# Gated layer of a twelve-layer kernel: values of two groups in one product, gate times values formed ahead of the root, two halves of query weights, weight turns behind the chain

### Which function is being tuned?

```python
q, k, v = rope(hs @ Wq.T), rope(hs @ Wk.T), hs @ Wv.T     # 32, 8, 8 heads of D = 128
dt = softplus(hs @ Win.T + dt_bias); g = dt * -exp(A_log_bias)
G = cumsum(g) within chunks of 128
y = (scores * decay) @ (v * dt)  +  (q * exp(G)) @ state of the chunk before
y = y / sqrt(mean(y * y, -1) + eps) * gnorm_w
y = y * (gate * sigmoid(gate))                             # gate = hs @ Wg.T
out = y.reshape(B, L, H * D) @ Wo.T
```

### What was edited?

Values of an even group and of the one after it are formed in one product of 256 columns in the even group's steps, and the odd group takes its half from a new tile. VectorE multiplies gate, gnorm weight and values while the sums of squares run, and afterwards multiplies that by the root; GpSimd's product of root and gate is gone. The sums of squares stand between the two halves of the queries, and ScalarE does the decay ahead of the root. Query weights have two buffers, taken in turn. Weight splits stand at other places in the engines' lists, and those of the following feed-forward layer (w_l2f) move from ahead of the layer to behind it. Cut to its core:

```diff
@@ -417,8 +419,9 @@
         wlb = pair(wA, 5120, 1, DIM)
         wqkv = {k: pair(wC, 0, KT, c["wide"]) for k, c in SOFTMAX.items()}
         wo = {k: pair(wC, 2 * KT * c["wide"], KT, DIM) for k, c in SOFTMAX.items()}
-        wq1 = pair(wC, 0, KT, DIM)
-        wkv1 = pair(wC, 4096, KT, 256)
+        wq1 = (pair(wC, 0, KT, DIM), pair(wA, 0, KT, DIM))
+        wk1 = pair(wA, 5120, KT, P)
+        wv1 = pair(wC, 4096, KT, 2 * P)
         wg1 = pair(wC, 6144, KT, DIM)
         wo1 = pair(wC, 10240, GH, DIM)
         fhl = wC[:, 14336:16384].rearrange("p (s c h t) -> p s c h t", s=2, c=TT, h=GH)
...
+        def of_heads(g, part):
+            return dram["w_l1a_kv"][g, :, :].rearrange("p (k a n) -> p a k n", k=KT, a=2)[:, part]
+        def key_chunk(g):
+            return of_heads(g, 0), "split", wk1[0][:, :, :], wk1[1][:, :, :]
+        def value_chunk(g):
+            at = slice(g % 2 * P, (g % 2 + 1) * P)
+            return of_heads(g, 1), "split", wv1[0][:, :, at], wv1[1][:, :, at]
+        def wide_chunks(what, g, pr):
+            h, l = (v.rearrange("p k n -> p (k n)") for v in pr)
+            src = dram["w_l1a_" + what]
+            return [(src[g, :, c:c + 512], "split", h[:, c:c + 512], l[:, c:c + 512]) for c in range(0, 2048, 512)]
+        def staged(slot, ch):
+            st = stage[:, slot, :]
...
-                for c in range(0, cols, 512):
-                    res.append((src[g, :, c:c + 512], "split",
-                                h[:, c:c + 512], l[:, c:c + 512]))
-            return res
+            gate = wide_chunks("g", g, wg1)
+            return wide_chunks("q", g, wq1[g % 2]) + [value_chunk(g + 1), gate[0], key_chunk(g)] + gate[1:] + wide_chunks("o", g, wo1)
         CHUNKS = {
             "l0a": chunks_of("w_l0a", wqkv["l0a"]) + chunks_of("wo_l0a", wo["l0a"]) + bias_chunks("b_l0a", bias_attn),
             "b1f": bias_chunks("b_l1f", bias_l1f),
-            "g0": group_chunks(0),
+            "g0": wide_chunks("q", 0, wq1[0]) + [value_chunk(0), value_chunk(1)] + wide_chunks("g", 0, wg1) + wide_chunks("o", 0, wo1),
             "b2a": bias_chunks("b_l2a", bias_attn),
+            "k0": [key_chunk(0)],
+            "b2f": bias_chunks("b_l2f", bias_l2f),
+            "loop": group_chunks(1),
             "l2f": chunks_of("w_l2f", w2f) + chunks_of("la_l2f", wla) + chunks_of("lb_l2f", wlb),
-            "next": group_chunks(1)[:10],
...
-        LOADS_L2A = (0, 3, 5, 7, 9, 11, 13, 16)
+        WREADY = {1: "l0a", 3: "b1f", 6: "l2f", 7: "l2a", 9: "l3f", 10: "l3a"}
+        LOADS_L2F = (0, 3, 5, 6, 6, 6, 6, 6)
...
@@ -771,28 +790,26 @@
                 newton(3, n)
                 straight("b2a", n, n + 1)
             E.need_layer("res", 2)
-            straight("l2f")
+            straight("k0")
+            straight("b2f")
             L = 4
-            def tail(step):
+            def rests(step):
                 E.to(L, step)
-                E.need("rs", 2)
-                E.need("gt", 2)
-                E.sig(pool.tensor_tensor(lrs, lrs, lsg, ALU.mult), "tt")
                 for c in range(TT):
                     E.need("fh", c + 1)
                     E.sig(pool.tensor_tensor(fcol(1, c), lrs[:, c * 512:(c + 1) * 512], f32(fcol(0, c)), ALU.subtract), "fl")
-            def group(g, i):
+            def group(g):
                 def main(b):
                     E.to(L, g * BATCH + b)
                     if b == 0:
                         pool.wait_ge(S["gready"], 3)
-                        if i is not None:
+                        if g:
                             E.need("dex", 0)
                         E.link(pool.tensor_copy(gs_, GG[:, :, g * GH:(g + 1) * GH]))
@@ -802,34 +819,38 @@
...
+                def weights(i, step, name, k, *chunks):
+                    if 0 <= i < GROUPS - 1:
+                        E.to(L, step)
+                        E.need(name, k)
+                        for c in chunks:
+                            group_split(E, pool, i, c)
                 for b in range(BATCH):
+                    step = g * BATCH + b
                     main(b)
+                    if b == 0:
+                        weights(g - 1, step - 1, "pg", 1, 7, 9)
+                    if b == 1:
+                        weights(g - 1, step - 2, "out", 2, 11, 13)
+                    if b == 2 and g:
+                        weights(g, step - 3, "pq", 1, 1, 3)
+                    if b == 2 and not g:
+                        weights(g, step - 2, "pq", 1, 1, 3)
+                    if step:
+                        rests(step - 1)
                     if b == BATCH - 1:
-                        nextw(b, at, at + 4, "pq", 1)
-                    if b or i is not None:
-                        tail(g * BATCH + (b - 1))
-                    if b == 0 and i is not None:
-                        nextw(-1, 0, 4, "out", 2)
-                nextw(3, at + 4, at + 6, "pk", 1)
-                nextw(3, at + 6, at + 10, "pg", 1)
-            group(0, None)
-            for g in range(1, GROUPS):
-                group(g, g - 1)
-            tail(GROUPS * BATCH - 1)
+                        weights(g, step, "pg", 1, 5)
+            for g in range(GROUPS):
+                group(g)
+            rests(GROUPS * BATCH - 1)
             newton(5, 0)
-            straight("b2f")
             E.need_layer("res", 4)
             for n in range(1, 8):
                 newton(5 + n // 4, n % 4)
+                straight("l2f", LOADS_L2F[n - 1], LOADS_L2F[n])
                 straight("l2a", LOADS_L2A[n - 1], LOADS_L2A[n])
             E.to(7, BATCH - 1)
             E.need("qkv", 6)
...
@@ -1068,7 +1089,7 @@
                         E.to(l, g * BATCH + b)
                         E.need("pg", 1)
-                        E.need("tt", 0)
+                        E.need("ff", 0)
                         for j in range(2):
                             E.sig(act.activation(gview(j), PS[:, 3 + j, :].rearrange("p (h c i) -> p h c i", h=2, c=TT),
                                                  ACT.Exp, scale=-1.0), "ge")
@@ -1082,9 +1103,9 @@
                             E.sig(act.activation(lsq[:, c * 512:(c + 1) * 512], PS[:, 6 + c, :], ACT.Square), "sq")
                     for b in range(BATCH):
+                        decay(b)
                         if b or not first_group:
                             norm(g * BATCH + (b - 1))
-                        decay(b)
                         if b or not first_group:
                             his(g * BATCH + (b - 1))
                         gate(b)
...
@@ -1423,12 +1444,22 @@
                 dve.wait_ge(S["gstore"], 16)
+                def scaled(step):
+                    E.to(l, step)
+                    E.need("gt", 2)
+                    for c in range(TT):
+                        E.need("sq", c + 1)
+                        z = lsg[:, c * 512:(c + 1) * 512]
+                        E.sig(dve.scalar_tensor_tensor(z, PS[:, 6 + c, :], gcol, z, ALU.mult, ALU.mult), "zz")
                 def finish(step):
                     E.to(l, step)
-                    E.need("tt", 1)
                     for c in range(TT):
-                        E.sig(dve.scalar_tensor_tensor(lrs[:, c * 512:(c + 1) * 512], PS[:, 6 + c, :], gcol,
-                                                       lrs[:, c * 512:(c + 1) * 512], ALU.mult, ALU.mult), "ff")
+                        E.need("rs", c + 1)
+                        E.need("zz", c + 1)
+                        at = slice(c * 512, (c + 1) * 512)
+                        E.sig(dve.tensor_tensor(lrs[:, at], lrs[:, at], lsg[:, at], ALU.mult), "ff")
                 def res(step, b):
                     E.to(l, step)
...
-                        E.sig(dve.tensor_copy(lv, PS[:, 2, 256:512]), "rk")
+                        ins = rope(lk, PS[:, 2:3, 0:SEQ], 1)
+                        if g % 2 == 0:
+                            E.link(ins)
+                            both = PS[:, 5, :].rearrange("p (t a d) -> p a t d", t=TT, a=2)
+                            dve.tensor_copy(lv.rearrange("p (t d) -> p t d", t=TT), both[:, 0])
+                            ins = dve.tensor_copy(lvs[:, b, :].rearrange("p (t d) -> p t d", t=TT), both[:, 1])
+                        E.sig(ins, "rk")
                     def gate(b):
...
@@ -1486,29 +1522,31 @@
                                                                ALU.mult, ALU.mult)
                             E.sig(ins, "mm")
-                    at = 0 if i is None else 4
+                    def weights(i, *chunks):
+                        if 0 <= i < GROUPS - 1:
+                            for c in chunks:
+                                group_split(E, dve, i, c)
                     for b in range(BATCH):
+                        step = g * BATCH + b
                         queries(b)
-                        if b == BATCH - 1:
-                            group_split(E, dve, i, at + 1)
+                        if step:
```

(139 more changed lines are left out.)

### What does the profiler show before the change?

One profiled execution on the slowest core, in us unless ns is written; L12 is line 12 of the kernel. 1 busy time (PEld: TensorE's weight loads), 2 busy tenths in 40 slices (PEclk: granted clock), 3 DMA queues, 4 the chain that ended last, 5 costly groups with the idle time before them and its releaser, 6 DMA issues.

```text
span 2272.2 us, 35166 instructions
## 1 busy us (share of the span) xinstructions
PE 2015.7 (89%) x13686; PEld 1601.6 (70%) x13686; DVE 1349.7 (59%) x2653; ACT 1030.7 (45%) x1835; POOL 798.2 (35%) x1019
## 2 busy tenths in 40 slices
PE   4777898785999999999999999958899979899997
PEld 4655675674788888888888888837677747677765
DVE  4478765456566666666666666644656634756653
ACT  2323344441455555555555555534355534344442
POOL 5629996572133333333333333346000125100001
PEclk9867997895999999999999999989999979989998
DMA  3100000111111111211111212112000011000001
GB/s 96 34 1 2 1 2 2 45 42 33 31 47 56 47 57 47 56 47 57 47 57 47 56 47 56 47 37 61 1 2 2 23 35 47 1 2 2 2 2 38
DMA packets 40436, 74.69 MB, mean 33 GB/s; under 512 B 4912, under 2 KB 5552, under 8 KB 40272
## 3 DMA queue, kind: packets, MB, share of 16 engines
q1 hardware_dynamic: 29248, 54.01, 7.6%
q10 hardware_dynamic: 10544, 17.83, 3.2%
q0 software_dynamic: 480, 0.60, 0.1%
HBM read 69.80 MB, written 2.23 MB: 32 GB/s over the span
## 4 chain that ended last, share of the span: by engine, by line
PE 69%; DVE 14%; issue 5%; POOL 5%; ACT 5%; DMA 1%; ACTq 1%; SPq 0%; DVEq 0%; POOLq 0%
PE PS L1562 43%; PE PS L1791 4%; PE PS L1773 3%; PE PS L1905 3%; PE PS L1681 2%; PE PS L1755 2%; ACT fa L937 2%; PE PS L1737 2%; PE PS L1849 2%; DVE small L1243 2%; DVE fa L1447 1%; ACTq L990 1%; PE PS L1912 1%; PE PS L1915 1%; PE PS L1913 1%
## 5 line engine op out<-in xcount | busy, mean ns | idle before, releaser
L1562 PE MATMUL PS<-wC,xT 128*128 128x256 f32 (+3 forms) x1968 | 322.3, 319 | 7.8 <-DVE xT L1337 4.5
L1562 PEld LDWEIGHTS PS<-wC,xT 128*128 128x128 f32 x1968 | 278.7, 197 | 33.8 <-issue 10.1
L937 ACT ACTIVATE fa<-PS 128x384 f32<-128x384 f32 (+1 forms) x384 | 181.0, 525 | 217.5 <-PE PS L1758 217.3
L1243 DVE TENSOR_REDUCE small<-PS 128x3 f32<-128x384 f32 (+1 forms) x384 | 213.3, 598 | 100.1 <-PE PS L1737 97.3
L615 POOL CAST wC<-stage 128x512 fp32r<-128x512 f32 x110 | 69.0, 627 | 463.9 <-PE PS L1562 352.5
L1562 PE MATMUL PS<-xT,wC 128*128 128x256 f32 x1728 | 229.7, 292 | 1.9 <-DMA scratch_G<-fa 1.9
L1562 PE MATMUL PS<-rt,wC 128*128 128x256 f32 x1728 | 228.3, 290 | 0.0
L1562 PEld LDWEIGHTS PS<-xT,wC 128*128 128x128 f32 x1728 | 214.5, 193 | 16.7 <-issue 12.9
L1562 PEld LDWEIGHTS PS<-rt,wC 128*128 128x128 f32 x1728 | 212.5, 191 | 15.3 <-issue 15.3
L1562 PE MATMUL PS<-wC 128*128 128x512 f32 x768 | 192.1, 406 | 23.2 <-POOL wC L785 23.2
L1562 PEld LDWEIGHTS PS<-wC 128*128 128x128 f32 x768 | 144.8, 189 | 70.5 <-issue 41.4
(11 more groups left out here) (264 smaller groups left out, 3984.1 us busy)
## 6 DMA issues: line engine op xcount, KB each, us to landing
fa<-scratch_G ACTq DMA_DIRECT2D x66, 256.0 KB, 4.2
stage<-in_w_l1a_q SPq DMA_DIRECT2D x36, 256.0 KB, 3.1
stage<-in_w_l1a_g SPq DMA_DIRECT2D x36, 256.0 KB, 3.2
stage<-in_w_l1a_o SPq DMA_DIRECT2D x32, 256.0 KB, 3.0
stage<-in_w_l1a_kv SPq DMA_DIRECT2D x18, 256.0 KB, 3.0
stage<-in_w_l2a SPq DMA_DIRECT2D x12, 256.0 KB, 2.8
stage<-in_w_l3a SPq DMA_DIRECT2D x12, 256.0 KB, 2.7
x<-in_x SPq DMA_DIRECT2D x4, 512.0 KB, 8.6
```

The source lines that it names most:

```text
L937: E.sig(act.activation(V.pt[:, 2 * (i % 2) + j, 0:cols], PS[:, j, 0:cols], ACT.Exp, scale=c["scale"]), "pt")
L1243: E.sig(dve.tensor_reduce(nm[:, o_ % 2, 0:n, h:h + 1].rearrange("p t h -> p (t h)"), PS[:, 2 + j, 0:384 if c["causal"] else 512].rearrange ...
L1562: ins = pe.matmul(dst, a, b_, start=(i == 0), stop=(i == len(terms) - 1), skip_group_check=True)
```

### How fast was the old version?

| | |
|---|---|
| time, median of 3 | 2272.99 us |
| the profiled execution's own time | 2274.13 us |
| its span | 2272.2 us |
| TensorE busy (share of the span) | 2015.7 us (89%) |
| VectorE / ScalarE / GpSimd busy | 1349.7 / 1030.7 / 798.2 us |
| mean granted TensorE clock | 0.929 |
| TensorE's share of the chain that ended last | 69% |

### What was predicted before the run?

TensorE was taken to bound the gated layer, busy 196.88 of 200 us. The sum was 2273 - 42 (value products) - 11 (stalls) + 12 (new odd-step stall), about 2232 us, between 2216 and 2250 in eight cases of ten.

### Faster or slower?

The kernel now needs 1.7% less time.

The kernel takes 2238.14 us (median of 4, 2233.51 to 2238.83) where the kernel before took 2273.85: a ratio of 0.9832 with an interval of 0.9818 to 0.9847, 35.7 us less. The profiled execution took 2238.83 us, its span is 2237.0 us.

A forecast was written before the change was run, and what follows sets the result against it.

The forecast's parts named there:

- Merged value products: Gated layer's value projection: two groups in one product cost about 3.0 us in 16 even steps, nothing in odd; saves about 42 us.
- New wait in odd steps: Odd steps, queries' end to rotated key: VectorE needs 8.0 against TensorE's 7.5 us, stalling 0.5 to 1 us, 8 to 16 in all.
- Lost waits given back: TensorE stalls in the layer: GpSimd's multiplication off the chain, earlier sums of squares, moved weight splits give back 8 to 14 us.
- first two terms: In the gated layer: merged value projection, about 42 us less, and fewer TensorE stalls, some 8 to 14 us less.
- The strongest way to slower: Rotated keys and weight splits at a group change hold TensorE over 2 us every step, near 2290 us; slower 0.04.
- The weight splits behind the layer: Weight splits moved behind the gated layer may cost the next two layers a few microseconds.

### Why was the prediction right, and where its terms were off?

The prediction was 2232 us (2216 to 2250), faster at 0.93; measured were 2238.14 us. **The main cause: the layer gave up 35.7 us in two halves. The values of two groups in one product take 38 us of work from TensorE, which the layer's end hangs on, and new waits leave 18.1 us of that; with GpSimd's multiplication of root and gate still there, hardly any of it turns into time. The rest of the change gives 17.6 us even without the merged product, 14.2 of them in the last steps of the groups.** With each group's own values put back, and all else as changed, the kernel took 2253.05 us (ratio to the kernel before 0.9904 instead of 0.9832). With GpSimd's multiplication put back, and the values merged, it took 2262.16 us (0.9941), and the odd steps, which have no value products, took 27.98 us in the mean: no less than the 27.96 us of a step that forms its own values. With the odd groups' value products simply left out of the kernel before, 45 us of busy time, it took 2268.92 us (0.9967), 7.5 us less than before. By the layer's length in the traces: neither 927.2 us, the rest without the merged product 909.6, the old order without the odd products 918.4, both parts 891.5.

- *Merged value products, 42 us.* The argument, that 128 columns cost nearly what 256 do, was right. In the kernel before, the weight loads of the 24 products fill their time (2.77 of 2.80 us), and after it those of the 256-column products do too (2.95 of 3.04):

```profile
1002.42 2.77 PEld L1562 LDWEIGHTS PS<-wC,rt 128*128 128x128 f32 x24
1002.53 2.80 PE L1562 MATMUL PS<-wC,rt 128*128 128x128 f32 x24
```

```profile
583.34 2.95 PEld L1600 LDWEIGHTS PS<-wC,xT 128*128 128x128 f32 x24
583.46 3.04 PE L1600 MATMUL PS<-wC,xT 128*128 128x256 f32 x24
```

  That the loads set this pace is read from these rows; no run tries it. The size was a little high, because lengths of pipelined groups were added. From the first value product's start to that of the group behind it are 2.63 us before (581.34 to 583.97) and 2.88 after (583.46 to 586.34), so 16 x 2.63 - 16 x 0.25 = 38.1 us. With the odd steps' new wait taken away, by leaving half of their query rotation out, the layer was 874.8 us, 34.8 shorter than with each group's own values: nearly all of it is there. The page "TensorE: Matmul & The Clock Gate" of the Trainium skill, section "Back-to-back issue gap", says that the spacing is set by weight load and product together, and gives 81 ns for 128 columns and 131 for 512. The rows above fit the first; the figures here are others: 110 ns for 128 columns (2.63/24), 120 for 256 (2.88/24) and 245 for 512 (1412.26 to 1418.15, 24 products).

- *New wait in odd steps, 0.5 to 1 us each, 8 to 16 us.* Right in place, and at the upper end in size. The scores (queries times rotated key) wait 0.77 us for the key, 12.6 us in all, and an odd step is 26.30 us where it is 25.28 without the wait: 16 us over the layer, or some 19 us of time (2220.93 us, ratio 0.9750 against 0.9832, with half of the rotation left out). It is a matter of VectorE's time and not of its order: with the key rotated ahead of the finish (VectorE's last multiplication, from which the outputs' operand is made) the kernel took 2241.51 us (0.9852), and 16.4 us of waits stood ahead of the outputs instead.

- *Lost waits given back, 8 to 14 us.* This term was too small, and its reasons (GpSimd's multiplication off the chain, sums of squares earlier, weight splits elsewhere) were mixed. The rest of the change alone shortens the layer by 17.6 us: 14.2 in the last steps of the groups, 3.0 at the last output. The 3.0 us are GpSimd's: with its multiplication back, the last output waits 10.83 us again instead of 7.83. The 14.2 us are not shown to be: with the multiplication back, the last steps of the even groups take 28.2 us, like their others, and so they do with the sums of squares back behind the queries and the root ahead of the decay (28.16; the whole kernel 2242.05 us, 0.9849). The places of the weight splits were not tried by themselves, but the trace of the kernel before points at them. In the last step of a group VectorE has two splits between its query rotation and the finish, 2.5 us:

```profile
1004.47 0.42 DVE L615 CAST wC<-stage 128x512 fp32r<-128x512 f32 x1
1004.92 0.98 DVE L616 TENSOR_TENSOR wC<-stage,wC 128x512 fp32r<-128x512 f32 x1
...
1010.08 0.42 DVE L615 CAST wC<-stage 128x512 fp32r<-128x512 f32 x1
1010.53 0.69 DVE L616 TENSOR_TENSOR wC<-stage,wC 128x512 fp32r<-128x512 f32 x1
```

  The finish there begins 11.5 us after the rotation (999.60 to 1011.14); in the next step, which has no splits there, 8.1 us (1030.29 to 1038.42), and no wait stands ahead of its outputs.

- *What the prediction did not see* is that its first two terms do not simply add: the merged product is worth hardly anything while GpSimd's multiplication is there. It counted GpSimd's 2.40 us as a link of the chain to the outputs and the VectorE passes at their undisturbed 1.23 us. In fact the old chain had no room for a shorter step: in the step at 1028 us before, the low halves end at 1042.41 and the outputs begin at 1042.90. And the multiplication slows VectorE besides: with it back, the last pass of the query rotation took 2.83 us instead of 1.22, the scores waited 30.4 us instead of 12.6, and the layer was 27 us longer. With the old order most of the saved work comes back as waiting: with the odd products left out of the kernel before, three odd steps of four lost 2.63 us of products and became 0.86 us shorter.

- *The strongest way to slower*, over 2 us of waiting in every step, did not come. It came near in the odd steps of the kernel with GpSimd's multiplication back (16 waits, most of 1.9 us, the longest 2.9), and even that one stayed faster than the kernel before.

- *The weight splits behind the layer* cost the layers after it nothing: from the layer's end to the end of the span are 771.2 us, 773.2 before.

The sum: 38.1 us of products and 17.6 us of the rest, less about 16 us of odd waits and 3.3 us of short waits in the first step of odd groups that the profile puts down to no engine, is 36.4; the layer gave 35.7. (Where the sums of squares stood behind the queries, waits of 2.8 us at that place end with GpSimd's weight split.) That the forecast came within 6 us is in part luck: 3.9 us too much for the products and some 7 too little for the new waits stand against 6.6 too little for the waits given back.

### What carries over to other kernels?

Work taken from the engine that sets the time is worth only what the chains beside it have to spare: before counting it, read how long before its use each operand is ready (here 0.5 us), and shorten those chains in the same change. An engine off the path can hold the path through another engine's operands: look for one operation whose length jumps when a second engine runs beside it. Products that take nearly as long as wider ones (here 110 ns for 128 columns, 120 for 256) are worth widening, even across two passes of a loop.

### What did the hardware show beyond expectation?

VectorE's additions of two SBUF operands and GpSimd's multiplication did not run side by side. With the multiplication back in the changed kernel, GpSimd's ran from 974.42 to 976.82; VectorE's, begun at 975.07, ended at 977.90, 1.61 us later than its 1.22 us. Before the change the key's last pass paid: 2.56 us in the step at 1000 us, 1813 ns in the mean over 600 to 1440 us, against 476 ns after. The page "SBUF — State Buffer" of the Trainium skill, section "Who interferes with whom", says that a VectorE instruction with two SBUF inputs contends with a GpSimd instruction that reads SBUF, that the ports they share are an exclusive lock, and that the order of issue decides which is blocked. The trace agrees: 1.75 us of GpSimd's were left when VectorE's began, and 1.75 and 1.22 are 2.97, near the 2.83 that it took.

A wait can also cost TensorE its clock, though not each one does. In the kernel before with odd value products left out, TensorE waited 2.20 us ahead of the outputs in the last step of each odd group, four times. Twice the granted clock was 0.79 in the 8 us from there, and the 24 products took 7.31 and 7.33 us; twice it stayed at 1.00, and they took 5.72 and 5.69. With GpSimd's multiplication back, four of the waits of 1.91 us ahead of the scores left the clock at 0.62 to 0.66, and the scores took 4.2 to 4.5 us instead of 2.84 (5.8 us of the 27 that this kernel's layer was longer); the others, one of 2.44 us among them, left it at 1.00. After the 7.83 us ahead of the layer's last output with the change, the clock was 0.50, the lower level of 1.2 GHz. Among the waits of 1.9 to 2.4 us the length does not tell the cases apart; what does stays open. Two of the four waits of 2.20 us, that of 7.83 and that of 2.44 in the view of windows (after the busy times stand the clock, the DMA share and GB/s):

```profile
785.25:793.25 8.00, 8.00 (x31) 5.71 (x31) 7.04 (x19) 3.63 (x4) 4.10 (x4) 1.00 0.19 66
1009.00:1017.00 8.00, 7.60 (x26) 5.96 (x27) 5.52 (x16) 4.03 (x4) 4.50 (x5) 0.79 0.19 66
```

```profile
1457.70:1461.70 4.00, 3.95 (x9) 3.17 (x10) 0.00 (x0) 0.00 (x0) 0.00 (x0) 0.50 0.00 0
```

```profile
980.90:989.00 8.10, 8.06 (x30) 5.68 (x31) 3.89 (x13) 4.67 (x4) 2.20 (x2) 1.00 0.00 0
```
